# Input transfers moved behind the first segment's stacks in one DMA queue

**Profiler page.** How to read it: one execution, slowest core, us unless ns; L and a number is a source line. 1 busy time by engine, 2 the same in 40 slices (tenths; PEclk the granted TensorE clock), 3 DMA queues, 4 the chain that set the end, 5 groups by cost and what they waited for, 6 DMA issues and landing times.

```text
span 1411.8 us, 22821 instructions
## 1 busy us (share of the span) xinstructions
PE 1262.9 (89%) x8548; PEld 599.6 (42%) x8548; DVE 740.5 (52%) x1503; ACT 955.2 (68%) x1428; POOL 438.8 (31%) x368
## 2 busy tenths in 40 slices
PE   5769998999789899799889989898899999979998
PEld 2446555565546566556512122222222222235665
DVE  2237787878669898878700224212411230056776
ACT  4214444434187777333399988898899989958885
POOL 4414554555034344575560000000000000034552
PEclk9889999999899999999989999999999999999999
DMA  8896889987210000023111111111000000000001
GB/s 250 139 121 116 130 146 144 140 134 119 25 42 1 1 1 1 1 70 124 61 41 44 38 31 30 31 31 31 23 23 23 23 23 23 1 1 1 31 31 61
DMA packets 74148, 81.45 MB, mean 58 GB/s; under 512 B 8368, under 2 KB 62256, under 8 KB 74032
## 3 DMA queue, kind: packets, MB, share of 16 engines
q1 hardware_dynamic: 74032, 79.93, 28.8%
HBM read 54.73 MB, written 25.17 MB: 57 GB/s over the span
## 4 chain that ended last, share of the span: by engine, by line
PE 30%; ACT 12%; issue 9%; POOL 4%; DVE 4%; SPq 0%; DMA 0%; ACTq 0%; POOLq 0%; DVEq 0%
PE psum L1721 10%; ACT prob L1758 10%; PE psum L1709 5%; PE psum L1261 4%; POOL prob L1513 4%; PE psum L1231 3%; PE psum L1744 2%; DVE x L384 2%; PE psum L1241 1%; PE psum L1730 1%; PE psum L1737 1%; PE psum L979 0%; PE psum L1249 0%; PE psum L1221 0%; ACT gate L1282 0%
## 5 line engine op out<-in xcount | busy, mean ns | idle before, releaser
L1758 ACT ACTIVATE prob<-psum 128x1024 f32<-128x1024 f32 x512 | 477.0, 1172 | 33.7 <-PE psum L1709 33.3
L1721 PE MATMUL psum<-prob,v_all 128*32 128x512 f32 x2048 | 280.5, 620 | 0.0
L1709 PE MATMUL psum<-q_stack,k_stack 51*128 51x512 f16 x1024 | 183.7, 394 | 29.2 <-ACT prob L1758 11.5
L1777 DVE COPY oT<-psum 128x512 f32<-128x512 f32 x32 | 22.1, 692 | 288.0 <-PE psum L1721 288.0
L1709 PEld LDWEIGHTS psum<-q_stack,k_stack 51*128 51x128 f16 x1024 | 42.1, 93 | 292.2 <-ACT prob L1758 263.0
L1358 POOL TENSOR_TENSOR hidden<-gate 128x512 f32<-128x512 f32 x64 | 74.8, 1168 | 274.3 <-ACT gate L1282 269.4
L959 PE MATMUL psum<-xT,w_first 128*128 128x512 f16 x512 | 121.3, 382 | 9.7 <-ACT gate L1000 5.1
L1169 POOL TENSOR_TENSOR total<-total,square_h 128x512 f32<-128x512 f32 x56 | 81.8, 1461 | 128.0 <-ACT square_h L1020 126.1
L718 DVE TENSOR_TENSOR scored<-psum,decay 128x512 f32<-128x512 f32 x128 | 85.5, 683 | 25.8 <-PE psum L558 25.4
L460 POOL TENSOR_TENSOR tq_diff<-tq_mag,tq_raw 128x512 f32<-128x512 bf16 x8 | 9.4, 1169 | 284.5 <-DVE tq_mag L451 284.5
L525 PE MATMUL psum<-xT,w_qkvu 128*128 128x512 f32 x128 | 69.5, 675 | 10.2 <-DMA w_qkvu<-in_w_qkvu 10.1
(11 more groups left out here) (185 smaller groups left out, 2196.0 us busy)
## 6 DMA issues: line engine op xcount, KB each, us to landing
parts_dram<-parts SPq DMA_DIRECT2D x32, 384.0 KB, 3.2
q_stack<-parts_dram SPq DMA_DIRECT2D x96, 128.0 KB, 8.9
k_stack<-parts_dram SPq DMA_DIRECT2D x96, 128.0 KB, 9.6
parts_dram<-parts SPq DMA_DIRECT2D x32, 256.0 KB, 2.8
q_stack<-parts_dram SPq DMA_DIRECT2D x96, 64.0 KB, 2.1
k_stack<-parts_dram SPq DMA_DIRECT2D x96, 64.0 KB, 2.1
xT<-in_xT SPq DMA_DIRECT2D x8, 512.0 KB, 8.5
x<-in_x SPq DMA_DIRECT2D x4, 1024.0 KB, 12.1
```

Source lines behind the costliest of these rows:

```text
L1709: m = e.matmul(pairs[r][:, h * N:(h + 1) * N], A.k_stack[head_rows(h), s, pair, kb * P:(kb + 1) * P], A.q_stack[head_rows(h), s, pair, th ...
L1721: m = e.matmul(bank[OUT_BANK][j * HP:(j + 1) * HP, :], v_all[:, b * TB + kb, unit * HU + j, :], A.prob[:, n % 3 * 2 + j // 2, j % 2 * N:(j ...
L1758: e.activation(A.prob[:, buf, :], pairs[k % 3][:, :], ACT.Exp, scale=SCORE_SCALE).then_inc(signals["a_exp"], 1)
```

**Old kernel.**

| what | value |
|---|---|
| median of 3 runs | 1412.29 us (1412.2 to 1415.85) |
| profiled execution | 1413.56 us, span 1411.8 us, granted clock 0.958 |
| TensorE busy, of 10 us, from 20 / 30 / 40 / 50 / 60 / 70 us on | 4.51 / 7.37 / 6.59 / 10.00 / 6.20 / 10.00 |
| TensorE busy, 80 to 100 us | 12.79 of 20 us |
| TensorE busy, 100 to 150 / 150 to 200 / 200 to 300 / 300 to 340 us | 43.74 / 44.51 / 93.89 / 38.12 us |
| DMA queue q1, whole span | 79.93 MB, 28.8% of 16 engines |

**Task.**

```
qkvu = x @ W_qkvu.T;  q, k, v, u = split(qkvu, 4);  q = silu(q);  k = silu(k)
per block of 32 rows, carried over blocks:
    out = (q * q_decay) @ kv + ((q @ k.T) * diag_decay) @ v
    kv  = block_decay * kv + (k * k_decay).T @ v
o = out * rsqrt(mean(out * out) + 1e-6);  y = (u * o) @ W_out.T
x = layernorm(x + y)
```

**Change tried.** The transfers of xT's second segment, of w_out and of the four quarters of x (1 MB each) are issued by SyncE behind the second half of segment 0's stacks, and no longer ahead of the list of steps. Nothing else differs.

```diff
             load_xT(0)
             e.dma_start(L.w_qkvu[:, :, 0:2 * D], w_src[:, :, 0:2 * D]).then_inc(signals["w_qk_in"], 16)
             e.dma_start(L.w_qkvu[:, :, 2 * D:4 * D], w_src[:, :, 2 * D:4 * D]).then_inc(signals["w_vu_in"], 16)
-            load_xT(1)
-            e.dma_start(L.w_out[:, :, :], w_out_d.rearrange("(k p) n -> p k n", p=P)).then_inc(signals["w_out_in"], 16)
-            for b in range(B):
-                e.dma_start(x[:, b * TB:(b + 1) * TB, :], x_d[b * S:(b + 1) * S, :].rearrange("(n p) d -> p n d", p=P)).then_inc(signals[f"x_in{b}"], 16)
             for kind, *a in lin.steps:
...
                         for stack, blk, part in ((L.q_stack, half, qp), (L.k_stack, KB + half, kp)):
                             src = part_d[0][b, blk, part, :, t:t + T].rearrange("(h d) t -> d h t", d=HD)
                             e.dma_start(stack[r * HD:(r + 1) * HD, half], src).then_inc(signals[f"lin_stack{half}"], 16)
+                    if s == 0 and half == 1:
+                        load_xT(1)
+                        e.dma_start(L.w_out[:, :, :], w_out_d.rearrange("(k p) n -> p k n", p=P)).then_inc(signals["w_out_in"], 16)
+                        for b in range(B):
+                            e.dma_start(x[:, b * TB:(b + 1) * TB, :], x_d[b * S:(b + 1) * S, :].rearrange("(n p) d -> p n d", p=P)).then_inc(signals[f"x_in{b}"], 16)
```

**Outcome.** The edit cost 0.66% of the run time.

The change makes the kernel slower: 1423.51 us in the median of 6 runs (1420.12 to 1425.0), against 1413.85 us of the kernel before, measured beside it (6 runs, 1412.2 to 1415.85). The ratio is 1.0066, with a 95% interval of 1.0046 to 1.0085. The profiled execution after has a span of 1421.4 us, 9.6 us more than before.

A forecast was written before the change was run, and what follows sets the result against it. In the first 90 us no engine is full: TensorE waits for bytes through one in-order queue. A 2 us early gain and a partly absorbed 15 us stall leave segment 1's fetch 10 us later: 1412.3 + 10 = 1422 us, range 1416.5 to 1428.

The forecast's parts named there:

- The early gain: Start of segment 0: first stores of parts no longer behind x, first scores at 41.5 instead of 43.41; gain 2 us.
- The stall in front of the projection: Segment 1's projection, waiting for xT behind the second half's stacks: TensorE restarts near 59.5, 15 us later, part absorbed.
- The wrong link: Segment 1's parts stores land behind w_out and x near 73, holding ScalarE's fourth block and TensorE's k transposes until about 75.
- The transposes: Segment 1's next transposes of k on TensorE: ran at 65.00, would run at about 75.
- most of the loss stays: Segment 1's stack fetch also 10 us later; TensorE nearly full from 100 us on, so nothing gives it back.

**Why the prediction was right, with one link of its chain wrong.**

The forecast was 1422 us, 10 us slower; the kernel took 1423.51 us, 9.66 us more than the 1413.85 us before. The direction, the size and most dates held. One link did not, and that the size came so close is luck in part, as two errors in it cancelled.

**The cause, as measured.** The fetch of segment 1's stacks leaves 8.65 us later (83.71 for 75.06 us from the start), and segment 1's scores begin 8.36 us later (100.58 for 92.22). Either of the two moves does it alone. With only xT's second segment behind segment 0's stacks the scores began at 101.35 us and the kernel took 1421.32 us; with only w_out and x there they began at 99.94 us, and it took 1424.96 us; the kernel before took 1411.53 us beside both. With neither ahead of segment 1 the scores began at 88.28 us, and the kernel took 1413.89 us. So the two costs run side by side, and don't add.

**The early gain was underrated.** The forecast gave 2 us for stores that no longer stand behind x. The first scores came 3.5 us sooner (39.93 for 43.41 us), as ScalarE's wait for a store fell from 5.96 to 2.03 us and the first fetch left 3.1 us sooner (24.33 for 27.46 us).

**The stall in front of the projection held.** TensorE works in order, and segment 1's projection waits for xT. It was expected at 59.5 us and began at 58.21 us, after 16.84 us of waiting, 13.6 us later than before. The reason is order in one queue: xT was issued at 47.01 us, behind stacks whose issue began at 41.44 us. From 44 to 55 us the queue moved 116 to 120 GB/s, the rate of the stacks, and xT was there at 58.21 us. With xT at the front the same projection began at 41.13 us. The Trainium skill, page "DMA: Bandwidth & Descriptors", section "Queues, rings and completion order", says that each of the DMA engines takes the descriptors of a ring in their order; the trace agrees, with xT landing 11.2 us after its issue.

**The wrong link: what ends last after that stall.** The forecast said that the store of segment 1's first block, landing behind x near 73 us, holds ScalarE and through it TensorE's transposes of k, until 75 us. The store did land late, at about 74.5 us, and ScalarE waited 3.05 us for it, but TensorE waited only 0.56 us at those transposes. It had begun its projections so late that they and the scores between them filled the time: from 58.2 to 83.2 us it was busy 24.43 of 25.00 us. With xT late and x out of the way altogether, TensorE was busy 23.84 of 23.90 us and the fetch left at 83.19 us, half a microsecond sooner than after the change, and the kernel was no faster (1426.95 us). Behind a late xT the wait for the store costs about 1 us: from the begin of the projection to the fetch it is 25.50 us with x in the way and 24.33 us without. Only where xT is early does that store decide: with only w_out and x late, ScalarE waited 19.50 us for it, and TensorE 17.02 us.

**Two sizes that cancelled.** The transposes were expected 10 us later; they came 11.7 us later (76.70 for 65.00 us). Then 3 us came back, through the clock. In the kernel before, TensorE idled 3.80 us ahead of them, and the window behind shows a granted clock of 0.57; after the change it hardly idled, and the clock stayed at 1.00. In the kernel before, the wait of 3.80 us came from ScalarE too, which stood 6.28 us, until 62.77, for a store. Windows of the kernel before, and then of the kernel after (us, then the busy us and instructions of PE, PEld, DVE, ACT and POOL, the granted clock, DMA share, GB/s):

```profile
65.00:72.60 7.60, 7.60 (x40) 4.44 (x41) 2.20 (x5) 2.06 (x6) 4.88 (x5) 0.57 0.29 103
```

```profile
58.20:62.80 4.60, 4.59 (x16) 1.68 (x17) 0.00 (x0) 0.71 (x2) 0.00 (x0) 0.50 1.10 348
...
76.70:81.30 4.60, 4.60 (x41) 2.94 (x41) 2.20 (x5) 2.05 (x6) 4.60 (x5) 1.00 0.25 85
```

The same stretch of the program, some 40 matmuls, took 7.6 us before and 4.6 us after. The books close: the projection begins 13.6 us later; the wait at the transposes is 3.2 us shorter (0.56 for 3.80); the clock gives 3.0 us back; the rest of the way from the projection's begin to the transposes, waits left out, takes 1.4 us more (17.93 for 16.56), with its first 4.6 us at a clock of 0.50 after the long stall, where the first 3.4 us had run at 0.56 in the kernel before. 13.6 - 3.2 - 3.0 + 1.4 = 8.8 us, against the 8.65 us seen at the fetch.

**From there to the end most of the loss stays, as forecast.** The fetch of segment 7's stacks leaves 8.66 us later (340.98 for 332.32 us), the MLP's first matmuls come 6.7 us later (396.63 for 389.97 us), and the end 9.6 us later. A drift by some microseconds either way is seen in all the profiled executions: with only xT late the loss was 9.05 us at segment 1's fetch and 3.6 us at the end of that execution, with only w_out and x late 8.37 and 13.7 us. What causes it stays open, and so does how much of the end's 9.66 us, beyond the 8.65 us at the fetch, is due to the change.

**What to carry to other kernels.**

Taking bulk loads from the head of a queue is no gain by itself: ask what stands behind their new place, and which in-order engine meets its data first. Here a 0.5 MB operand that TensorE needs next went behind 1.5 MB of stack transfers at 116 to 120 GB/s, and 4.25 MB that nobody needed yet went in front of stores that the next fetch hangs on. When a change makes two things late, look for the maximum of the two chains before adding their costs, and expect that undoing one of them may bring nothing, as here (1424.96 and 1421.32 us, against 1423.51 us with both).

**What the hardware showed that was not expected.**

A longer pause of TensorE did not cost more clock behind it. The kernel before stopped TensorE for 3.80 us in the middle of its projections, and the stretch behind, at a granted clock of 0.57, took 7.6 us. The changed kernel put one pause of 16.84 us ahead of the projections, ran its first 4.6 us at 0.50, and met the same stretch at 1.00, in 4.6 us. With only w_out and x late, a pause of 17.02 us stood where the one of 3.80 us had stood; the same stretch took 6.2 us, and the 7.2 us behind the pause were granted 0.75. So neither the length of a pause nor its place alone sets what it costs, and these runs do not show what does. The Trainium skill, page "TensorE: Matmul & The Clock Gate", Part 1, describes a gate that passes either half or all of the clock, 1.2 or 2.4 GHz. The trace agrees, with 0.50 and 1.00 in windows that lie wholly at one level.
